# Expert weights loaded as runs of following rows, with sums over interleaved features and inner units

**Profiler page.** One profiled execution on the slowest core, in us unless ns is written; L12 is line 12 of the kernel. 1 busy time (PEld: TensorE's weight loads), 2 busy tenths in 40 slices (PEclk: granted clock), 3 DMA queues, 4 the chain that ended last, 5 costly groups with the idle time before them and its releaser, 6 DMA issues. The chain is left out here.

```text
span 7560.0 us, 92644 instructions
## 1 busy us (share of the span) xinstructions
PE 3840.8 (51%) x19132; PEld 2501.9 (33%) x19132; DVE 3675.9 (49%) x7173; ACT 2072.7 (27%) x3823; POOL 4424.1 (59%) x4006
## 2 busy tenths in 40 slices
PE   6211110577743333336666666555555554688862
PEld 3100100233310001014444444444444433577751
DVE  8000000688889999975555555522222227111125
ACT  0000000233369999951111111200000001232212
POOL 1677777577745555547777777277777774111134
PEclk9555555899976666668777777777777765899985
DMA  0000000233321000024455555444444563687852
GB/s 10 15 9 8 9 7 1 58 85 84 84 82 31 28 28 28 28 45 91 90 90 90 90 90 88 98 142 146 141 142 139 164 148 94 218 271 245 261 173 67
DMA packets 390251, 703.02 MB, mean 93 GB/s; under 512 B 103864, under 2 KB 248766, under 8 KB 381984
## 3 DMA queue, kind: packets, MB, share of 16 engines
q0 software_dynamic: 166464, 327.16, 20.9%
q1 hardware_dynamic: 216512, 343.08, 13.7%
q10 hardware_dynamic: 7200, 32.03, 1.1%
HBM read 513.06 MB, written 188.94 MB: 93 GB/s over the span
## 5 line engine op out<-in xcount | busy, mean ns | idle before, releaser
L109 POOL DMA_INDIRECT slots_by_target<-pay,target_slot x831 | 964.5, 1161 | 660.3 <-PE OE L890 427.8
L968 POOL DMA_INDIRECT rowsS<-hyperedge_rows,idxS x928 | 1063.4, 1146 | 378.9 <-issue 254.3
L1425 POOL DMA_INDIRECT rows<-h_table,idxT x928 | 967.8, 1043 | 469.7 <-issue 265.3
L109 POOL DMA_INDIRECT slots_by_source<-pay,source_slot x831 | 880.8, 1060 | 436.4 <-issue 436.4
L1447 PE MATMUL pm<-rows,ohT 128*128 128x257 f32 x1856 | 642.2, 508 | 468.2 <-issue 240.3
L890 PE MATMUL OE<-Pb,xs 128*32 128x512 f32 (+1 forms) x2352 | 410.5, 862 | 737.7 <-DVE xs L754 475.8
L593 PE MATMUL running<-onehot_edge,onehot_node 128*128 128x512 bf16 (+1 forms) x2784 | 571.8, 355 | 227.2 <-DVE onehot_edge L574 65.1
L1447 PEld LDWEIGHTS pm<-rows,ohT 128*128 128x128 f32 x1856 | 462.0, 258 | 632.4 <-issue 542.6
L1021 PE MATMUL pmS<-rowsS,ohS 128*128 128x256 f32 x1856 | 625.2, 496 | 55.1 <-DVE rowsS L1142 32.4
L1500 DVE TENSOR_TENSOR ohT<-iota,edgesT 128x512 f32<-128x512 f32 x232 | 162.0, 699 | 926.2 <-DMA xin<-_gnn_hyperedge_attr_dram 407.6
L735 DVE SCALAR_TENSOR_TENSOR Pb<-negative_b,ai,low 128x1251 f32<-128x1251 f32 x392 | 588.8, 1525 | 14.0 <-ACT low L821 14.0
(11 more groups left out here) (326 smaller groups left out, 6337.8 us busy)
## 6 DMA issues: line engine op xcount, KB each, us to landing
w<-in_L_gnn_w_dram SPq DMA_DIRECT2D x322, 512.0 KB
expert_inputs<-zeroE SPq DMA_DIRECT2D x64, 1024.0 KB
negative_log_counts<-log_counts ACTq DMA_DIRECT2D x49, 625.5 KB
negative_log_counts<-no_edge POOLq DMA_DIRECT2D x49, 625.5 KB
log_counts_in<-negative_log_counts SPq DMA_DIRECT2D x49, 625.5 KB
xt<-expert_inputs SPq DMA_DIRECT2D x161, 128.0 KB, 2.8
expert_outputs<-ye POOLq DMA_DIRECT2D x161, 128.0 KB, 3.9
rowsS<-hyperedge_rows,idxS POOLq DMA_INDIRECT x928
```

What stands on the lines that cost most here:

```text
L109: self.pool.indirect_dma_start(self.table[:, :], bass.IndirectOffsetOnAxis(ap=self.slot[:, c:c + 1], axis=0), self.pay[:, c, :], None, bou ...
L968: pool.indirect_dma_start(rows[:, n % B, q, :], None, k.OEB[:, :], bass.IndirectOffsetOnAxis(ap=idx[:, n * Q + q:n * Q + q + 1], axis=0), ...
L1425: pool.indirect_dma_start(rows[:, n % B, q, 0:FEAT], None, k.H[:, :], bass.IndirectOffsetOnAxis(ap=idx[:, n * Q + q:n * Q + q + 1], axis=0 ...
```

**Starting point.**

| what | value |
| --- | --- |
| median of 3 runs | 7578.43 us (7554.27 to 7579.75) |
| the profiled execution's own time | 7561.83 us |
| its span in the profile | 7560.0 us |
| TensorE matmul busy | 3840.8 us (51%) |
| GpSimd busy | 4424.1 us (59%) |
| DMA packets | 390251, of these under 2 KB 248766 |
| loads of the two weight matrices | 322 of 512 KB |

**Reference program.**

```python
# E = 64 experts, CAP = 1024 rows each, D = 256 features, H = 512 inner units, float32
h = buf[:E * CAP].reshape(E, CAP, D)
h1 = gelu(einsum('ecd,edh->ech', h, w1) + b1[:, None, :], approximate=False)
h2 = einsum('ech,ehd->ecd', h1, w2) + b2[:, None, :]
```

**Change tried.** The loads of `w1` and `w2` put following rows into one partition (row `p * 2 + c` of `w1`, `p * 4 + c` of `w2`, instead of `c * 128 + p`), so each partition takes one run of 4 KB from memory instead of two of 2 KB or four of 1 KB. The sums follow: a chunk c of the features is every second column of the rows, and a chunk c of the inner units every fourth column of `w1`. The transposes of the rows, the transposes of `b1` and the hidden sums so read their stationary operand with a step of 2 or 4 elements.

```diff
--- before.py
+++ after.py
@@ -1854,8 +1854,8 @@
                 sp.wait_ge(s_y, t + 1)
                 sp.sem_inc(idle["sp"], 1)
                 sp.dma_start(xt[:, u, :], k.xbuf[bass.ds(at * P, P), :]).then_inc(s_lx[u], 16)
-                sp.dma_start(w1[:, u, :, :], k.w1[bass.ds(e, 1), :, :].rearrange("a (c p) n -> p (a c) n", p=P)).then_inc(s_ld[u], 16)
-                sp.dma_start(w2[:, u, :, :], k.w2[bass.ds(e, 1), :, :].rearrange("a (c p) n -> p (a c) n", p=P)).then_inc(s_ld[u], 16)
+                sp.dma_start(w1[:, u, :, :], k.w1[bass.ds(e, 1), :, :].rearrange("a (p c) n -> p (a c) n", p=P)).then_inc(s_ld[u], 16)
+                sp.dma_start(w2[:, u, :, :], k.w2[bass.ds(e, 1), :, :].rearrange("a (p c) n -> p (a c) n", p=P)).then_inc(s_ld[u], 16)
                 sp.dma_start(b2[:, u, :], k.b2parts[bass.ds(e, 1), :, :].rearrange("a j n -> (a j) n")).then_inc(s_ld[u], 16)
             tiles(sp, load)
 
@@ -1863,7 +1863,7 @@
         def _(pe):
             pe.wait_ge(s_in, loaded)
             for c in range(HK):
-                last = pe.transpose(pT[:, 0, c * EXPERTS:(c + 1) * EXPERTS], b1r[:, c * P:(c + 1) * P],
+                last = pe.transpose(pT[:, 0, c * EXPERTS:(c + 1) * EXPERTS], b1r[:, :].rearrange("e (i c) -> e c i", c=HK)[:, c, :],
                                     k.ident[0:EXPERTS, 0:EXPERTS])
             last.then_inc(s_bt, 1)
             pe.sem_inc(s_y, B)
@@ -1878,7 +1878,7 @@
                 pe.wait_ge(s_xT, t + 1)
                 pe.sem_inc(idle["pe"], 1)
                 for c in range(2):
-                    last = pe.transpose(pT[:, u, c * P:(c + 1) * P], xt[:, w, c * P:(c + 1) * P], k.ident[:, :])
+                    last = pe.transpose(pT[:, u, c * P:(c + 1) * P], xt[:, w, :].rearrange("p (i c) -> p c i", c=2)[:, c, :], k.ident[:, :])
                 last.then_inc(s_tr, 1)
 
             def hidden(t, w, loaded):
@@ -1890,7 +1890,7 @@
                 pe.sem_inc(idle["pe"], 1)
                 for c in range(HK):
                     for d in range(2):
-                        last = pe.matmul(pH[:, u, c, :], w1[:, w, d, c * P:(c + 1) * P], xT[:, u, d, :],
+                        last = pe.matmul(pH[:, u, c, :], w1[:, w, d, :].rearrange("p (i c) -> p c i", c=HK)[:, c, :], xT[:, u, d, :],
                                          start=(d == 0), stop=(d == 1))
                 last.then_inc(s_h, 1)
 
```

**Estimate beforehand.** Tiles at about 4.9 us made a stage of some 790 us, against 665 us for TensorE alone; about 125 us hung on loads. Saving about half, some 60 us, with strided loads adding nothing, gave 7515 us, range 7440 to 7650 us.

**Effect.** Run time went up by 2.2%.

The changed kernel takes 7720.31 us (median, 7715.11 to 7729.53) against 7559.78 us before (7525.91 to 7585.9) in the same comparison: a ratio of 1.0215, 95% interval 1.0195 to 1.0235. The profiled execution after spans 7724.9 us, against 7560.0 us.

A forecast was written before the change was run, and what follows sets the result against it.

The forecast's parts named there:

- leave room: Strided weight loads of the hidden sums: float32 columns at about 0.9 ns each were thought to leave room for the stride.
- strongest way to a slower kernel: Hidden sums: each strided load takes twice as long, some 170 us more, 7750 us; slower by over 0.5% had chance 0.26.
- The idle time ahead of the hidden sums: TensorE's wait between a tile's transposes and hidden matmuls, 2.27 us in one tile; about 125 us of the stage hang on loads.
- TensorE's 4.13 us a tile: TensorE's own time for a tile in the stage, 665 us in all, which keeps the rest after the gain.
- weights landing late: Ahead of the hidden sums: the prediction's reading of the 2.27 us idle, though the trace named a VectorE copy.
- The weights land a fifth sooner.: Weight loads in 256 pieces of 4 KB: if so, about half of the 125 us goes, some 60 us.
- no slack: Hidden sums on TensorE: sixteen loads take 1.86 us beside 1.95 us of matmuls, so any slowing shows directly.

**Why the prediction was wrong.**

**The main cause.** The change made the kernel slower by 2.15% (1.95 to 2.35%) because TensorE loads the first matrix with a step of four float32 elements, and such a weight load takes twice as long: sixteen of them 3.81 us a tile instead of 1.86 us. With the old loads and the steps alone the kernel took 1.021 times as long as before, the same as with the whole change; with the 4 KB loads alone it was 1.0012 (0.9987 to 1.0037), and with the whole change, but a step of two instead of four in the hidden sums, 1.0018 (0.9993 to 1.0044).

**The step that decided it.** The prediction held that float32 columns at about 0.9 ns each "leave room" for the strided load, so it put the load's cost at nothing and gave most of its weight to that. It was an opinion without a row behind it, and it failed: 0.9 ns a column became about 1.9 ns (3.81 us over 16 loads of 128 columns). The room is there for a step of two: read that way, sixteen loads took 1.97 us. At a step of four it is gone. The Trainium skill, page SBUF — State Buffer, section "Door 1: The DMA port swizzle", says that reads come in lines of 16 bytes and need two hits in a line for full rate. The traces agree with that but for a few per cent: with two float32 to the line the sixteen loads took 6% longer, with one to the line 105%. The same note counts a stride of four float32 as free; for these weight loads it was not, and the measurement decides.

**The way to the other side.** The prediction named what happened as its strongest way to a slower kernel, each strided load taking twice as long, and sized it nearly right: 1.86 us more a tile (measured 1.95), less what it swallows of the time that a tile took beyond TensorE's own, 0.8 us (measured 0.9, from 5.04 to 4.13 us), some 170 us (the stage grew by 170 us, the kernel by 161 us). That part did not hang on what the idle time came from, since a TensorE that needs 6.1 us a tile has no idle time left ahead of the hidden sums, and the stage's granted clock was 1.00. The prediction gave a slower kernel a chance of 0.26, and its range ended 70 us below the measured time.

**The idle time ahead of the hidden sums.** The prediction took all that the stage lasted beyond TensorE's 4.13 us a tile, 125 us, for idle time, and read it as weights landing late, against the trace, which named a copy on VectorE. That step failed too: the trace was right. Not all of it was idle, either. In 600 us of the stage of the kernel before, 120 tiles were stored, 496 us at 4.13 us each; of the 104 us beyond, TensorE was idle for 71 us and took 33 us longer over its work, in part at a lower clock (after an idle time of 2.83 us, sixteen hidden matmuls from 6841.65 us took 3.25 us instead of 1.95 us, and the granted clock was 0.50 of full speed, the lower level of 1.2 GHz, from 6842.5 to 6844.5 us). In one of the gaps ahead of the hidden sums, TensorE's transposes start at 6826.24 us and its hidden sums, which belong to the tile before the one transposed, only at 6828.89 us. The timeline of the kernel before has these lines inside it:

```profile
6827.99 0.42 DVE L1968 COPY ye<-pY 128x256 f32<-128x256 f32 x1 [5.89 <-POOLq L1990]
6828.33 0.41 DVE L1962 COPY xTe<-pTe 128x256 f32<-128x256 f32 x1
6828.86 1.86 PEld L1893 LDWEIGHTS pH<-xTe,w 128*128 128x128 f32 x16 [2.48 <-issue]
```

The short copy of the transposed rows (L1962) starts late because it stands in VectorE's order behind the copy of the outputs (L1968), and that one waited 5.89 us until GpSimd reported a store as landed (L1990). GpSimd waits for each store before it issues the next, and there are two output buffers. The waits of the kernel before from 6500 to 7280 us say it in sum, 663 us of it, and the instruction summary of the stores gives the time from issue to landing:

```profile
DVE ye L1968 <- POOLq L1990: 662.9, 155, 6.9
...
PE pH L1893 <- DVE xTe L1962: 84.6, 60, 3.3
```

```profile
DMA to landing us min/median/max: 2.0/3.9/6.2
```

From a store's issue GpSimd waited 3.9 us in the mean for its landing and issued the next 1.1 us later. So a tile took as long as one store's round, about 5 us, and not as long as its loads. With four output buffers and two stores in flight, and nothing else changed, the kernel before took 0.9829 (0.9791 to 0.9867) of its time and the stage 670 us instead of 806, at a granted clock of 1.00 instead of 0.97. (What the buffers would give with one store in flight is not shown.) With eight load buffers it took 1.0012. That is why the larger pieces could give nothing back in the first place.

**"The weights land a fifth sooner."** From this the prediction took its gain, some 60 us. The fifth was a guess, and mis-sized as well. In the packet records of the kernel before and of the run with the 4 KB loads alone (600 us of the stage, means), a tile's weights take the following: 512 packets of 1 KB at 48 ns and 256 of 2 KB at 114 ns make 3.37 us of sixteen engines; 256 packets of 4 KB at 196 ns make 3.14 us, 7% less. None of it reached the end: alone, the 4 KB loads took 1.0012 of the time before, and with two stores in flight, the kernel with 4 KB pieces (0.9843) and the one without (0.9829) agree within their intervals, as TensorE then sets the tile at about 4.2 us.

**What was right.** TensorE's 4.13 us a tile was the floor, as the run with two stores in flight shows (4.19 us). The weight loads had no slack in TensorE's own time: sixteen matmuls went from 1.95 to 3.88 us with them. In the kernel's time the slowing showed only as far as it outgrew the stores' round, from 5.04 to 6.10 us a tile.

**What to carry to other kernels.**

Price a step in a stationary operand before spending it on a longer DMA run: where weight loads are as long as the matmuls they feed, a doubled load goes straight into that engine's time for the tile, while the DMA's saving counts only if the loads set the tile. When the trace names a short instruction as the releaser of a wait, ask what held that instruction back on its own engine before naming another cause. A stage with idle time on every busy engine may be paced by a round trip of a transfer, such as one store waited for at a time, which no busy share shows.

**What the runs showed of the hardware.**

- In the hidden sums, float32 weight loads of 128 columns with a step of two elements took 6% longer (1.97 against 1.86 us for sixteen), with a step of four 105% longer (3.81 us). The cost jumps between the two instead of growing evenly. The 6% is not the price of every load with a step of two: the transposes' two loads went from 0.36 to 0.41 us in the median.
- Packets of 1, 2 and 4 KB took 46, 84 and 159 ns in the median in the same stage: nearly proportional to their bytes, so a third as many packets for the same weights saved only 7% of the engines' time by the means under load (3.37 to 3.14 us a tile) and 10% by the medians.
- With two stores in flight the core moved 314 GB/s over 500 us, the DMA engines 0.97 busy, where one store at a time had left it at 261 GB/s.
